# Loading the next chunk ahead of stacking, and a wait for the bias rows moved to their first use, in a convolution and wavelet kernel

## The chip, the core and the metric

The kernel runs on one core of a Trainium2 chip. The metric is the device time of one execution in microseconds (us), from the first to the last instruction and a little around them. Smaller is better.

## What is computed

Two layers with residual connections work on `x` of shape 16 x 64 x 112 x 112 in fp32 (16 images, 64 channels). Layer 0 is a group norm, a 3x3 convolution with four expert kernels, and a mix of the four whose weights come from a small attention on the pooled channels. Layer 1 is a group norm, a dual-tree wavelet transform (row and column filters), a complex two-layer channel mix on the high bands, and the inverse transform.

```python
def _gn(v, G=32, eps=1e-5): ...          # group norm over pairs of channels
x = x + _L0_conv_ref(_gn(x), conv_w, att_w1, att_w2)   # sum_k aw[b,k] * conv3x3_k(gn(x))
x = x + _L1_conv_ref(_gn(x), w1, w2, b1, b2)           # inverse(mix(forward(gn(x))))
```

The expert kernels are mixed into one 3x3 kernel per image ahead of the convolution, since the output is linear in them. The bias `b2` of the second mix becomes a rank-few image; the kernel keeps it as 16 extra rows ("bias rows") on partitions 112 to 127 of the tile `x1`, so that the matmul that adds the residual adds the bias too.

## The kernel before

All 16 images run through the same stages, one after the other; each engine has its own instruction stream and they meet only in counting semaphores.

**One image on TensorE.** `conv_bank` (L363 to L378) does 8 output rows: 30 matmuls over the stacked input `xs` (L369) and 15 over `xp` (L375); there are 14 such banks. Bank `kk` takes the PSUM slot of bank `kk - 2` and waits for `x1_sum`, which VectorE raises after it has reduced that bank (L969). Then come the column filters of unit 0 (`column_step`), and for each of the two units (p = 0 and 1, 32 channels each) `mixing` and `inverse`. `inverse` has eight steps e; in each TensorE does row matmuls (L470, L479, L484) into PSUM, ScalarE (`i_hi`, L729) and VectorE (`i_lo`, L816) evict them as two fp16 parts into `I`, and TensorE does the column matmuls from `I` (`cols_bands`, L507) and the residual (`cols_residual`, L495 and L497). VectorE writes the outputs from PSUM into `O` (L1017, `o_ready`). In p = 0 the inverse also carries the column filters of unit 1 and, ahead of its last `cols_bands`, a first `row_step` (L408) of unit 1, whose second half waits for VectorE's `t_lo`. In p = 1 the first bank of the next image's convolution (`first_bank`) is done just ahead of the last `cols_bands`; it waits for the end of VectorE's chain `a_chain`, whose last link is the second write of `wpair`.

**The next image's input.** It is read twice from memory in 7 chunks of 8 rows per half image (`load_chunk`, two DMAs of 224 KB, L258), through the two slots of `xc`. During the convolution `measure_loads` loads all seven once for the statistics; VectorE measures them (L839), one half chunk after each bank's evictions, and waits there for the load. Its last two loads (q = 7 and 8) are already chunks 0 and 1 again, for the second reading. During the inverses VectorE normalises a chunk in place at every even step e (`normalise`, L844), where it waits for the load, ScalarE casts it into one of the two slots of `xring` (`ring_hi`, L738), and GpSimd writes the low part (`ring_lo`, L1199, which raises `chunk_lo`). `ring_hi` of chunk q also waits until all eight copies of chunk q - 2 have left its slot.

**SyncE issues every DMA, in program order.** After the store of each odd step e (L296) it waits for `chunk_lo` and stacks chunk q = 4p + (e - 1)/2: four copies `xring` to `xs` (L277), four to `xp` (L282). Then it loads chunk q + 2 (L302). SyncE is thus the queue that sets the order of stores, copies and loads. On VectorE the order of an inverse step is: `normalise` (even e), `i_lo(e + 1)`, output e, and in p = 1 a piece of the attention chain. The loop's first loads for the next image (`measure_loads`) stand behind the last store.

**Setup.** SyncE stacks the seven chunks of image 0 one after the other, then issues 16 small DMAs for the bias rows (L329), and then enters the loop with `measure_loads`. TensorE waits for all 16 before its first convolution bank (L610), though only `cols_residual` reads these rows:

```python
            pe.wait_ge(S["setup_chain"], N_SETUP)
            pe.wait_ge(S["bias_rows"], 16 * 4 * EG)
            pe.wait_ge(S["consts_in"], 16 * len(late_loads))
            pe.wait_ge(S["pads"], 2)
            first_bank(0)
```

Of the kernel before, what the change touches and what calls it, by code (L numbers as in the profile page):

```python
# [25 lines left out]
EG = 4  # L26
NE = PC // EG
CH = 8
NCH = HALF // CH
# [96 lines left out]
def dynconv_dtcwt_kernel(nc, A, out):  # L126
# [8 lines left out]
    with ctx:  # L135
# [76 lines left out]
        S = {n: ctx.enter_context(nc.semaphore(n)) for n in names}  # L212
# [19 lines left out]
        SPLIT = NE // 2  # L232
# [14 lines left out]
        def straight(first, last, body, unroll=2):  # L247

            for i in range(first, last):
                body(i, (i - first) % unroll, (i - first) // unroll)  # L250

        @block.sync
        def _(sp):
            def load_chunk(n, q):

                for f in range(2):
                    c0 = (q % NCH) * CK
                    sp.dma_start(xc[64 * f:64 * f + 64, q % 2, :],  # L258
                                 xin[bass.ds(n, 1), f, :, c0:c0 + CK].rearrange("a c n -> (a c) n"))\
                      .then_inc(xc_in[q % 2], 16)  # L260

            def measure_loads(n, nn):

                for q in range(NCH + 2):
                    if q >= 2:
                        sp.wait_ge(S["bst_done"], nn * 2 * NCH + 2 * (q - 1))
                    else:
                        sp.wait_ge(S["chunk_lo"], nn * NCH - 1 + q)
                    load_chunk(n, q)

            def stack_chunk(nn, q):

                sp.wait_ge(S["chunk_lo"], nn * NCH + q + 1)
                for part in range(2):
                    for f in range(2):
                        r0 = 1 + f * HALF + q * CH
                        sp.dma_start(xs[64 * part:64 * part + 64, r0:r0 + CH, :],  # L277
                                     xring[64 * f:64 * f + 64, q % 2, part, :, :]).then_inc(xs_in[q % 2], 16)
                for odd in range(2):
                    for f in range(2):  # L280
                        m0 = (f * HALF + q * CH) // 2 + 1 - odd
                        sp.dma_start(xp[64 * odd:64 * odd + 64, m0:m0 + CH // 2, :],  # L282
                                     xring[64 * f:64 * f + 64, q % 2, 0, 1 - odd:CH:2, :]).then_inc(xs_in[q % 2], 16)

            def load_experts():
                sp.dma_start(cw, A["cw"][:, 0:(NEXP - 1) * TAPS]).then_inc(cw_in, 16)

            def store_and_split(n, u, p, after, nn):

                if p == 1:  # L290
                    sp.wait_ge(S["m1_done"], (u + 1) * NG)
                    sp.wait_ge(S["r_lo"], (u + 1) * NG)
                    load_experts()
                for e in range(NE):
                    sp.wait_ge(S["o_ready"], u * NE + e + 1)
                    sp.dma_start(outv[bass.ds(n, 1), :, e * EG + p * PC:(e + 1) * EG + p * PC, :].rearrange("a h c w -> (a h) c w"),  # L296
                                 O[:, e % 2, :, :]).then_inc(o_out[e % 2], 16)
                    q = p * SPLIT + e // 2
                    if e % 2 and q < NCH:
                        stack_chunk(nn, q)  # L300
                        if q + 2 < NCH:
                            load_chunk(after, NCH + q + 2)  # L302

            for s in range(2):
                sp.sem_inc(o_out[s], 16)

            sp.dma_start(xc[:, 0, 0:512], A["m1raw"]).then_inc(S["weights_in"], 16)
            sp.dma_start(rt[:, :, :, :].rearrange("p a b c -> p (a b c)")[:, 0:256], A["m2raw"]).then_inc(S["weights_in"], 16)
            for name in first_loads:
                sp.dma_start(k[name][:], A[name]).then_inc(S["weights_in"], 16)  # L310
            for q in range(NCH):
                for f in range(2):
                    sp.dma_start(x0[64 * f:64 * f + 64, q * CK:(q + 1) * CK], xin[0, f, :, q * CK:(q + 1) * CK])\
                      .then_inc(x0_in[q], 16)
            for name in stat_loads:
                sp.dma_start(k[name][:], A[name]).then_inc(S["stats_in"], 16)
            for name in late_loads:
                sp.dma_start(k[name][:], A[name]).then_inc(S["consts_in"], 16)
            sp.dma_start(cw_last[:], A["cw"][:, (NEXP - 1) * TAPS:NEXP * TAPS]).then_inc(cw_in, 16)
            sp.wait_ge(S["setup_chain"], N_SETUP)  # L320
            load_experts()
            sp.wait_ge(S["pads"], 1)
            for q in range(NCH):
                stack_chunk(0, q)
            sp.wait_ge(S["bias_lo"], 1)
            rows = x1w[:, 0:C * H].rearrange("p (g c h) -> p g c h", c=EG, h=H)
            for part in range(4):
                for c in range(EG):
                    sp.dma_start(rows[H + 4 * part:H + 4 * part + 4, :, c, :],  # L329
                                 bias_parts[16 * part + 4 * c:16 * part + 4 * c + 4, :, :]).then_inc(S["bias_rows"], 16)  # L330
            with sp.Fori(0, B) as b:
                nxt = (b + 1) % B
                measure_loads(nxt, b + 1)
                for p in range(UNITS):
                    store_and_split(b, b * UNITS + p, p, nxt, b + 1)
            for s in range(2):
                sp.wait_ge(xs_in[s], (B + 1) * 128 * XS_CHUNKS[s])
                sp.wait_ge(o_out[s], (B * UNITS * (NE // 2) + 1) * 16)
# [3 lines left out]
        def _(pe):  # L342
# [3 lines left out]
            def x1_channel(part, ch):  # L346
                return x1w[0:W, bass.ds((part * C + ch) * H, LW)]
# [140 lines left out]
            def cols_residual(u, p, e):  # L488

                if e >= 2:  # L490
                    pe.wait_ge(S["o_ready"], u * NE + e - 1)
                bank = F_BANKS[e % 2]
                for c in range(EG):
                    ch = p * PC + e * EG + c
                    mm(PS[:, bank, 112 * c:112 * c + 112], x1w[:, bass.ds(ch * H, LW)], k["irest"][:], start=(c == 0), stop=False,  # L495
                       skip_group_check=True)
                    mm(PS[:, bank, 112 * c:112 * c + 112], x1_channel(1, ch), k["irest"][0:W, :], start=False, stop=False,  # L497
                       skip_group_check=True)
# [23 lines left out]
            def mixing(u, p, sums, early, between):  # L522

                if p == 0:
                    pe.wait_ge(S["t_hi"], (u + 1) * NS1)
                    row_step(u, 0, lo_wait=(u + 1) * NS1)
                row_step(u, 1, banks=Z_SECOND)
                sums()
                mix1(u, p, 0, 0, False)
                row_step(u, 2, 1)  # L530
                mix1(u, p, 1, 1, True)
                early()
                mix2(u, p, 0, 0, False)
                row_step(u, 3, 3)
                mix1(u, p, 2, 0, True)
                mix2(u, p, 1, 1, True)
                between()

                def step(g, o, t):
                    row_step(u, g, g)  # L540
                    mix1(u, p, g - 1, (o + 1) % 2, True)
                    mix2(u, p, g - 2, o, True)
                straight(4, NG, step)
                mix1(u, p, NG - 1, 1, True)

                pe.wait_ge(S["rp_hi"], (u + 1) * NR)
                pe.wait_ge(S["rp_lo"], (u + 1) * NR)
                pe.wait_ge(S["tl_done"], (u + 1) * NTL)
                rows_low(u, 0)
                mix2(u, p, NG - 2, 0, True)  # L550
                mix2(u, p, NG - 1, 1, False, Y_LAST)
                rows_low(u, 1)
                pe.wait_ge(S["y_hi"], u * NG + NG - 1)
                pe.wait_ge(S["y_lo"], u * NG + NG - 1)
                cols_residual(u, p, 0)
                if p == 0:
                    column_step(u + 1, 1, 0, NEXT_BANKS[0], 0)
# [49 lines left out]
            attention_hidden(0)  # L607
            attention_logits(0)
            pe.wait_ge(S["setup_chain"], N_SETUP)
            pe.wait_ge(S["bias_rows"], 16 * 4 * EG)  # L610
            pe.wait_ge(S["consts_in"], 16 * len(late_loads))
            pe.wait_ge(S["pads"], 2)
            first_bank(0)
# [701 lines left out]
```

## Time and profile before

| | us |
|---|---|
| median of 3 runs | 3889.08 (3884.16 to 3894.86) |
| profiled execution, its own time | 3885.53 |
| its span, first to last instruction | 3883.7 |
| TensorE busy | 3455.7 (89% of the span) |
| VectorE busy | 2653.8 (68%) |
| ScalarE busy | 2056.3 (53%) |
| GpSimd busy | 1582.4 (41%) |
| mean granted TensorE clock | 0.993 of full speed |
| share of the 16 DMA engines, SyncE's queue | 26.8% |

The profile is one execution. Busy time leaves out waits, so the difference between TensorE's busy time and the span, 428 us, is what TensorE spent idle. A row of a timeline gives the start, the time of the group, the engine and line, the operation and in brackets the idle time ahead of it with what ended it. SPq is SyncE's queue; DMAs are listed there by their issue, not by their landing.

### The profile page before, as it was taken

To read this page: it belongs to the slowest core of one execution; us is meant where nothing else is said; L and a number is where in the kernel's file an instruction comes from. 1 tells how busy PE (TensorE), PEld (TensorE's weight loads), DVE (VectorE), ACT (ScalarE), POOL (GpSimd) and SP (SyncE) were. 2 spreads that over 40 slices of the span, in tenths; PEclk is the share of its full clock that TensorE was granted. 3 is DMA by queue.
4 is the path that set the end of the run, shared out by engine and by line. 5 is a ranking of instruction groups with operands and counts; after the bars stand their busy time and mean duration, and the time that the engine had idled before them with its cause. 6 is when DMAs were issued, how large, how long until landed. Compare 5 with 4: busy or idle time off the path is not lost.

```text
span 3883.7 us, 145916 instructions
## 1 busy us (share of the span) xinstructions
PE 3455.7 (89%) x59253; PEld 3045.6 (78%) x59253; DVE 2653.8 (68%) x4421; ACT 2056.3 (53%) x3740; POOL 1582.4 (41%) x1420
## 2 busy tenths in 40 slices
PE   1899998989889899989998999999898998989988
PEld 1788787887878778777787778878788787877877
DVE  4766767767677676766767676676776767767676
ACT  1563645636465463655636556364563646546365
POOL 2533534434344443434424353353443534444343
PEclk9999999999999999999999999999999999999999
DMA  5133230332303223131231313323033230322313
GB/s 126 30 76 88 67 78 21 87 76 67 83 24 96 60 67 92 37 95 39 67 97 45 90 30 76 88 67 74 26 84 80 67 83 21 98 61 67 92 34 92
DMA packets 330290, 266.90 MB, mean 69 GB/s; under 512 B 266016, under 2 KB 297648, under 8 KB 329648
## 3 DMA queue, kind: packets, MB, share of 16 engines
q1 hardware_dynamic: 329648, 257.69, 26.8%
q8 instruction: 482, 7.90, 0.9%
q14 instruction: 160, 1.31, 0.1%
HBM read 122.62 MB, written 51.38 MB: 45 GB/s over the span
## 4 chain that ended last, share of the span: by engine, by line
issue 33%; PE 28%; POOL 21%; SPq 6%; DVE 5%; DMA 3%; ACT 3%; POOLq 1%; DVEq 0%; ACTq 0%
POOL R L1195 12%; PE PS L369 10%; PE PS L375 7%; POOL TL L1214 4%; POOL RP L1205 3%; PE PS L484 3%; DMA xc<-in_x 2%; SPq L277 2%; PE PS L507 2%; SPq L282 2%; PE PS L479 1%; PE PS L470 1%; ACT zr L707 1%; ACT I L729 1%; DVE Y L816 1%
## 5 line engine op out<-in xcount | busy, mean ns | idle before, releaser
L1195 POOL TENSOR_TENSOR R<-zr,R 128x672 f16<-128x672 f32 x416 | 607.1, 1459 | 666.6 <-DVE R L987 666.6
L816 DVE TENSOR_TENSOR Y<-PS,Y 128x256 f32 (+3 forms) x896 | 456.9, 551 | 204.5 <-ACT Y L715 203.3
L369 PE MATMUL PS<-w,xs 128*128 128x192 f16 (+2 forms) x6750 | 496.6, 233 | 85.9 <-DMA x<-I 44.9
L1199 POOL TENSOR_TENSOR xring<-xc,xring 128x896 f16<-128x896 f32 x112 | 210.5, 1879 | 866.5 <-ACT xring L738 866.5
L369 PEld LDWEIGHTS PS<-w,xs 128*128 128x128 f16 x6750 | 478.4, 99 | 92.4 <-issue 51.6
L707 ACT ACTIVATE zr<-PS,b1s 128x448 f32<-128x448 f32 (+1 forms) x896 | 435.8, 539 | 204.7 <-POOL R L1195 173.4
L427 PE MATMUL PS<-zr,m1w 64*128 64x336 f16 x5376 | 464.6, 304 | 19.6 <-ACT zr L707 17.8
L980 DVE SCALAR_TENSOR_TENSOR zr<-PS,scol,zr 128x672 f16<-128x672 f32 x448 | 407.2, 912 | 98.5 <-ACT zr L699 94.6
L682 ACT CAST x<-PS 112x512 f32 (+1 forms) x224 | 131.1, 585 | 620.4 <-PE PS L375 620.4
L441 PEld LDWEIGHTS PS<-m2w,R 128*64 128x64 f16 x10752 | 224.0, 112 | 292.6 <-issue 201.4
L729 ACT CAST I<-PS 112x896 f16<-112x896 f32 x256 | 231.7, 905 | 396.1 <-PE PS L484 396.1
L484 PE MATMUL PS<-k_ihh,Y 128*128 128x112 f16 x6144 | 420.3, 213 | 0.0
L441 PE MATMUL PS<-m2w,R 128*64 128x64 f16 x10752 | 278.8, 197 | 153.5 <-DVE Y L816 77.4
L699 ACT ACTIVATE zr<-PS,scol 128x672 f16<-128x672 f32 x448 | 368.7, 824 | 77.1 <-PE PS L411 77.1
L1185 POOL TENSOR_TENSOR Y<-Y 112x512 f32<-112x512 f32 x208 | 264.0, 1269 | 312.5 <-ACT Y L688 310.5
L816 DVE TENSOR_TENSOR I<-PS,I 112x896 f16<-112x896 f32 x256 | 278.4, 1087 | 156.8 <-ACT I L729 156.5
L408 PE MATMUL PS<-k_rowf,T 112*128 112x112 f16 x1792 | 352.2, 214 | 35.4 <-DVE T L816 13.2
L715 ACT CAST Y<-PS 128x512 f32 (+1 forms) x448 | 262.1, 585 | 221.7 <-PE PS L448 209.8
L448 PE MATMUL PS<-m2w,R 128*128 128x128 f16 x5376 | 378.0, 220 | 0.0
L411 PE MATMUL PS<-k_rowf,T 112*128 112x224 f16 x1792 | 377.8, 259 | 0.0
L816 DVE TENSOR_TENSOR x<-PS,x 112x512 f32 (+1 forms) x224 | 154.6, 690 | 322.0 <-ACT Y L688 304.1
L427 PEld LDWEIGHTS PS<-zr,m1w 64*128 64x128 f16 x5376 | 229.3, 94 | 160.6 <-issue 23.5
(133 smaller groups left out, 7937.2 us busy)
## 6 DMA issues: line engine op xcount, KB each, us to landing
xc<-in_x SPq DMA_DIRECT2D x448, 224.0 KB, 3.6
xs<-xring SPq DMA_DIRECT2D x476, 114.0 KB, 2.7
out<-O SPq DMA_DIRECT2D x256, 196.0 KB, 3.3
xp<-xring SPq DMA_DIRECT2D x476, 57.0 KB, 2.2
zr<-in_cw SPq DMA_DIRECT2D x17, 864.0 KB, 4.4
Y<-in_x SPq DMA_DIRECT2D x14, 224.0 KB, 5.6
cw_last<-in_cw SPq DMA_DIRECT2D x1, 288.0 KB, 2.8
xc<-in_m1raw SPq DMA_DIRECT2D x1, 256.0 KB, 2.7
```

The source lines that it names most:

```text
L369: mm(PS[:, 6 + slot, lo * C:(hi + 1) * C], xsw[:, bass.ds((kk * ROWS + row) * WP + dx, LW)], w16[:, w0:w0 + (hi - lo + 1) * C], start=(row ...
L408: mm(o[:, 0:112], low, f[:, 112:224], start=(part == 0), stop=False, skip_group_check=True)
L411: i = mm(o[:, 112:336], high, f[:, 0:224], start=False, stop=(part == 1), skip_group_check=True)
L427: i = mm(PS[:, 2 + jj, 0:JG * RW], m1w[r, p, hp, wpart, :], mv, start=(n == 0), stop=(n == 5))
L441: mm(o1[64 * hp:64 * hp + 64], R[:, slot, dpart, jj, 0:64], m2w[:, p, wpart, 64 * hp:64 * hp + 64], start=(jj == 0 and dpart + wpart == 0) ...
L448: i = mm(o2, R[:, slot, dpart, jj, 64:192], m2w[:, p, wpart, :], start=(jj == 0 and dpart + wpart == 0), stop=(jj == 2 * JG - 1 and dpart ...
L484: i = mm(hi, Y2w[:, bass.ds(((dpart * 2 + hp) * PC + ch) * W, LW)], k["ihh"][:, f * 224 + hp * 112:f * 224 + hp * 112 + 112], start=False, ...
L699: nc.scalar.activation(Z[:, slot, 0, :, :], PS[:, banks:banks + JG, 0:ZW], ACT.Copy, scale=scol[:, p:p + 1]).then_inc(S["z_hi"], 1)
L707: ins = nc.scalar.activation(rt[:, :, :, :].rearrange("p (j q) b i -> p q j (b i)", j=JG)[:, :, :, c0:c1], PS[:, 2:4, 0:JG * RW].rearrange ...
L816: return v.tensor_tensor(o, a, b_, op)
L980: v.scalar_tensor_tensor(Z[:, slot, 1, :, :], PS[:, banks:banks + JG, 0:ZW], scol[:, p:p + 1], Z[:, slot, 0, :, :], ALU.mult, ALU.subtract ...
L1195: v.tensor_tensor(bands(slot, 1), rt[:, :, :, :], bands(slot, 0), ALU.subtract).then_inc(S["r_lo"], 1)
```

## The change

In the loop over the images SyncE's body is changed: after an odd store it waits for `chunk_lo`, issues the load of chunk q + 2, then the four copies to `xs`; the four copies to `xp` follow only after the next (even) store, and after the last store of a unit at once. In the setup the order of the copies stays as it was. TensorE's wait for the bias rows leaves the setup and stands in `mixing`, just ahead of `cols_residual(u, p, 0)`, so it is executed twice per image.

```diff
-            def stack_chunk(nn, q):
-
-                sp.wait_ge(S["chunk_lo"], nn * NCH + q + 1)
+            def stack_rows(q):
+
                 for part in range(2):
                     for f in range(2):
                         r0 = 1 + f * HALF + q * CH
                         sp.dma_start(xs[64 * part:64 * part + 64, r0:r0 + CH, :],
                                      xring[64 * f:64 * f + 64, q % 2, part, :, :]).then_inc(xs_in[q % 2], 16)
+
+            def stack_pairs(q):
+
                 for odd in range(2):
                     for f in range(2):
                         m0 = (f * HALF + q * CH) // 2 + 1 - odd
...
-                for e in range(NE):
+                def store(e):
                     sp.wait_ge(S["o_ready"], u * NE + e + 1)
                     sp.dma_start(outv[bass.ds(n, 1), :, e * EG + p * PC:(e + 1) * EG + p * PC, :].rearrange("a h c w -> (a h) c w"),
                                  O[:, e % 2, :, :]).then_inc(o_out[e % 2], 16)
-                    q = p * SPLIT + e // 2
-                    if e % 2 and q < NCH:
-                        stack_chunk(nn, q)
+
+                store(0)
+                for e in range(1, NE):
+                    store(e)
+                    q = p * SPLIT + (e - 1) // 2
+                    if q >= NCH:
+                        continue
+                    if e % 2:
+                        sp.wait_ge(S["chunk_lo"], nn * NCH + q + 1)
                         if q + 2 < NCH:
                             load_chunk(after, NCH + q + 2)
+                        stack_rows(q)
+                    if e % 2 == 0 or e == NE - 1:
+                        stack_pairs(q)
...
             for q in range(NCH):
-                stack_chunk(0, q)
+                sp.wait_ge(S["chunk_lo"], q + 1)
+                stack_rows(q)
+                stack_pairs(q)
...
                 pe.wait_ge(S["y_hi"], u * NG + NG - 1)
                 pe.wait_ge(S["y_lo"], u * NG + NG - 1)
+                pe.wait_ge(S["bias_rows"], 16 * 4 * EG)
                 cols_residual(u, p, 0)
...
             pe.wait_ge(S["setup_chain"], N_SETUP)
-            pe.wait_ge(S["bias_rows"], 16 * 4 * EG)
             pe.wait_ge(S["consts_in"], 16 * len(late_loads))
```

## Rows read from the trace of the kernel before

**Rows 1.** Who waited for whom: us in total, times, longest us.
```profile
DVE xc L844 <- DMA xc<-in_x: 124.0, 48, 5.3
...
PE PS L369 <- DMA x<-I: 44.9, 1, 44.9
...
PE PS L507 <- DVE I L816: 44.6, 48, 3.3
```

**Rows 2.** Timeline of TensorE, p = 1 inverse of the first image.
```profile
299.38 1.15 PE L507 MATMUL PS<-k_icol,I 112*128 112x112 f16 x20
302.95 1.15 PE L507 MATMUL PS<-k_icol,I 112*128 112x112 f16 x20
307.57 1.15 PE L507 MATMUL PS<-k_icol,I 112*128 112x112 f16 x20 [0.90 <-DVE I L816]
...
313.50 2.17 PE L369 MATMUL PS<-w,xs 128*128 128x64 f16 x30 [0.50 <-DVE wpair L816]
```

**Rows 3.** Timeline of VectorE, the same stretch and the image boundary.
```profile
305.68 0.74 DVE L844 TENSOR_SCALAR xc<-xc,sm 128x896 f32<-128x896 f32 x1 [2.81 <-DMA xc<-in_x]
...
318.00 0.62 DVE L1017 SCALAR_TENSOR_TENSOR O<-PS,crow 112x448 f32<-112x448 f32 x1 [3.08 <-PE PS L507]
...
325.49 0.63 DVE L839 BATCH_NORM_STATS2 bst<-xc 128x448 f32 x1 [2.23 <-DMA xc<-in_x]
```

**Rows 4.** Timeline of SyncE's queue, the same stretch.
```profile
295.61 2.45 SPq L277 DMA_DIRECT2D xs<-xring  x4
298.10 3.17 SPq L282 DMA_DIRECT2D xp<-xring  x4
301.38 1.18 SPq L258 DMA_DIRECT2D xc<-in_x  x2
...
318.97 1.13 SPq L296 DMA_DIRECT2D out<-O  x2
320.85 0.56 SPq L258 DMA_DIRECT2D xc<-in_x  x1
```

**Rows 5.** Timeline of TensorE, p = 0 inverse of the first image, its end.
```profile
232.50 0.22 PE L408 MATMUL PS<-k_rowf,T 112*128 112x112 f16 x1 [1.15 <-DVE T L816]
...
233.59 1.14 PE L507 MATMUL PS<-k_icol,I 112*128 112x112 f16 x20 [0.62 <-DVE I L816]
```

**Rows 6.** Timeline of TensorE, p = 1 inverse of the third image.
```profile
776.16 1.15 PE L507 MATMUL PS<-k_icol,I 112*128 112x112 f16 x20
...
789.62 1.15 PE L507 MATMUL PS<-k_icol,I 112*128 112x112 f16 x20
791.02 0.25 PE L369 MATMUL PS<-w,xs 128*128 128x64 f16 x3
```

**Rows 7.** Timeline of TensorE, p = 1 inverse of the last image.
```profile
3863.76 1.15 PE L507 MATMUL PS<-k_icol,I 112*128 112x112 f16 x20
...
3874.55 0.23 PE L369 MATMUL PS<-w,xs 128*128 128x64 f16 x2 [0.47 <-DVE wpair L816]
```

**Rows 8.** Window after the third image's stall: us, each engine busy, clock, DMA share, GB/s.
```profile
783.20:786.50 3.30, 3.27 (x36) 3.30 (x37) 3.27 (x4) 0.74 (x1) 2.16 (x1) 0.50 0.61 120
```

**Rows 9.** Timeline of SyncE's queue at the end of the setup.
```profile
64.21 2.60 SPq L282 DMA_DIRECT2D xp<-xring  x4
...
78.34 0.59 SPq L258 DMA_DIRECT2D xc<-in_x  x1
```

**Rows 10.** Timeline of TensorE, banks 0 and 3 of the first image.
```profile
79.70 3.60 PE L369 MATMUL PS<-w,xs 128*128 128x64 f16 x30 [44.91 <-DMA x<-I]
...
91.08 2.16 PE L369 MATMUL PS<-w,xs 128*128 128x64 f16 x30
```

**Rows 11.** The page's costliest groups: VectorE's eviction of a bank.
```profile
L816 DVE TENSOR_TENSOR x<-PS,x 112x512 f32 (+1 forms) x224 | 154.6, 690 | 322.0 <-ACT Y L688 304.1
```

**Rows 12.** Timeline of ScalarE, the ring cast of the last chunk.
```profile
306.54 0.94 ACT L738 CAST xring<-xc 128x896 f16<-128x896 f32 x1 [2.48 <-DVE xc L844]
```

**Rows 13.** The page's DMA issues: KB of each, median us from issue to landing.
```profile
xp<-xring SPq DMA_DIRECT2D x476, 57.0 KB, 2.2
```

## The prediction

> **What bounds the kernel now.** The page comes first: TensorE is busy for 89% of the span, the next engine for 68%, so the time is TensorE's work plus its idle time, and a saved wait counts only where TensorE idles for it. The list of who waited for whom says where [rows 1]. VectorE sat 124.0 us, 48 times (three per image), ahead of `normalise` for a load of `xc`. TensorE's column matmuls L507 sat 44.6 us, also 48 times, for VectorE's `i_lo`. And once TensorE sat 44.9 us in the setup for the bias rows.
>
> Next the timelines of one p = 1 inverse, to see whether the first wait makes the second. TensorE's steps are 3.57 us apart (299.38 to 302.95), and then the next L507 is late, with 0.90 us idle [rows 2]. VectorE waited 2.81 us for the load of chunk 6 just then, and `i_lo(5)` is behind that in its order [rows 3]. SyncE had had the chunk's slot free since before 295.61, but issued eight copies first and the load at 301.38 [rows 4]. So the chain is: copies, load, `normalise`, `i_lo`, column matmuls. The load is late by 301.38 - 295.61 = 5.77 us of issuing, and this is what the change takes out of its way.
>
> The same happens at the end of p = 0, where `normalise` of chunk 3 is late: the first `row_step` of unit 1 idles 1.15 us and the column matmuls behind it 0.62 us [rows 5].
>
> **The price, part by part.**
>
> *p = 1.* I measure from the column matmuls of step 4 to the next image's bank 0, because all losses of this stall fall in there: the idle time at L507, the wait of bank 0 for `wpair` (0.50 us, [rows 2]; VectorE's attention chain was pushed back too), and a slow clock. The first image takes 313.50 - 302.95 = 10.55 us, the third 791.02 - 776.16 = 14.86, the last 3874.55 - 3863.76 = 10.79 [rows 2, 6, 7]; the 16 of them sum to 190.7. Without the stall it is two steps of 3.57 and the 1.40 from the last column matmuls to bank 0 (789.62 to 791.02, [rows 6]): 8.54 us, and 16 x 8.54 = 136.6. The difference is 54.1 us.
>
> Will VectorE really be in time? The load now goes out at 295.6, right after the store of step 1. It took 305.68 - 301.38 = 4.3 us from issue to the released `normalise` [rows 3, 4], so it is there at 299.9. VectorE came to its wait at 305.68 - 2.81 = 302.87, 3.0 us later. So the wait goes altogether. What is late next is ScalarE's `i_hi(5)`: ScalarE was done with it at 306.54 - 2.48 = 304.06 [rows 12], so `i_lo(5)` starts at about 304.1 instead of one `normalise` (0.66) behind 305.68, 2.3 us earlier. `wpair` then releases bank 0 at 311.24 or so, and TensorE is ready at 302.95 + 8.54 = 311.49: no new wait, by 0.25 us.
>
> The third image shows what the clock adds. Its stall is the longest, and after it the granted clock stands at 0.50, the lower of the two levels, 1.2 GHz [rows 8]. Counting idle time alone (31.0 of the 44.6 us at L507 are this place; 3.7 are a constant 0.23 us at step 0, 9.9 the end of p = 0; and some 7 us ahead of bank 0) this part is worth 38 us; the other 16 us are matmuls at the lower clock and the short gaps. I take the 54, since no stall is left from which the clock would have to recover. The Trainium skill (TensorE: Matmul & The Clock Gate, Part 1) says the same in general: the slow clock is the idle state, and activity lifts it. By that rule the 54 stand; a reader who counts only idle rows gets the 38.
>
> *p = 0.* The 0.62 us stands in all 16 images: 9.9 us. The wait of L408 has over 0.25 us in nine images, 0.28 to 1.57, together 6.6 us; the first is shown in [rows 5]. Every load moves ahead by about the 5.8 us of its copies [rows 4], and the longest of the 48 waits is 5.3 [rows 1], so these go too. Together 16.5 us. It is passed on, since both units' chains start from these matmuls.
>
> *The image boundary.* VectorE measures the first chunk of the next image behind a wait of 2.23 us for its load, and bank 3 waits for the eviction behind that [rows 3]. This load is behind the last store. SyncE gave out the last two stores together at 318.97, although the last output was ready at 318.00 + 0.62 = 318.62 [rows 3, 4]: it was still stacking. The `xp` copies of chunk 6 now stand between stores 6 and 7, and the `xs` copies are gone by then, so SyncE should be free. This gives 0 to 1.0 us per image, and in the loop-end images nothing. I take 0.2, 3 us in all.
>
> *The start.* At first sight the moved wait frees 44.9 us. It does not, since TensorE's banks need VectorE, and VectorE's program is bank 0, measure, bank 1: it will stand at `measure`, for a load which SyncE issues behind the 16 bias DMAs, at 78.34 [rows 9], before and after the change alike. At the boundary this load was used 325.49 - 320.85 = 4.64 us after its issue [rows 3, 4], so here VectorE goes on at 83.0. Then 0.63 us for the measurement and two passes over bank 1 (about 0.65 each, the group's mean of 690 ns less overlap, [rows 11]): bank 3 starts at 84.9 instead of 91.08 [rows 10], 6.2 us earlier. After so long an idle stretch it will be a slow bank, as bank 0 was: 3.60 against 2.16 us for its first part [rows 10]. 6.2 - 1.4 = 4.8 us. Banks 0 to 2 run in the shadow of the wait.
>
> *What is added.* SyncE issues the same DMAs. A wait of TensorE per unit stands behind two others that end later; I take 0, at most 0.1 us each, 3 us. The `xp` copies of chunk q are one store later, and ScalarE's `ring_hi(q + 2)` waits for them. The tight place is chunk 4 and `ring_hi(6)`: `xs` copies 296.8 to 299.3, store 2, `xp` copies 299.8 to 302.4, landed 2.2 us later [rows 13] at 304.7. ScalarE comes there at 304.06. It casts for 0.94 us [rows 12] and is needed again for `i_hi(6)` when TensorE ends its rows, at about 306.5. So 0.9 us of cover is left. But one group of four in three takes longer to issue: 3.17 us here against 2.45 beside it [rows 4], up to 4. I take 0.4 us per image, 6 us in all (bounds 0 and 16); without cover each further microsecond would cost 16.
>
> Sum: 54.1 + 16.5 + 3 + 4.8 - 6 = 72.4 us. Against the profiled execution's 3885.5 (span 3883.7 and 1.8 around it) that is 3813.1. The median of the runs is 3.6 higher, and so the forecast is 3889.1 - 72.4 = 3816.7, say 3817 us, 1.9% less.
>
> **The rivals.**
>
> 1. *The wait goes, but half its gain is taken by the next one.* What speaks for it is the 0.9 us of cover of `ring_hi(6)` and the 0.25 us of `wpair`. If only the idle rows come back (38 + 9.9) and the cover is broken by 1 us in each image (16), the gain is about 32; in between, 50. That is 3839 to 3857. The Trainium skill has a rule on that side (DMA: Bandwidth & Descriptors, Queues, rings and completion order): each DMA engine works off its ring in order, so copies issued behind a load move behind it. By these rows the load has landed at 299.9 and the `xp` copies, which ScalarE waits for last, are issued from 299.8 on, so the rule delays only the `xs` copies, which nobody needs so soon.
> 2. *More comes back.* The clock also fell at several boundaries before bank 2 (about 1.4 us each time, as in [rows 10]), or the start gives more, because VectorE does not stand at `measure` as I think. The last chunk's copies are issued by 66.8 [rows 9], so the bank after bank 3 could start at 69 instead of one bank behind 91.08, at 94.4; that is 25 us and not 4.8. Together 3785 to 3800.
> 3. *No change.* If TensorE's idle time moved to the boundary, where bank 3 waits for the load of the next image whatever came before. Against it: that load follows the last store, which follows TensorE. 3880 to 3892.
> 4. *Slower.* ScalarE stands in order behind `ring_hi(6)`. It turns into a loss when the `xp` copies land more than 0.9 + 72/16, or 5.4 us later than worked out, because SyncE's store 2 or 4 is held by an output. A microsecond beyond that is 16 us: 3905. Nothing in the trace points there: SyncE gave out both last stores in one go [rows 4], so it is the queue that is late and not the output.
>
> **How the numbers follow.** Forecast 0.66 (its own range 3803 to 3832), rival 1 0.16, rival 2 0.11, rival 3 0.04, rival 4 0.03. About 0.3% (12 us) is what the runs can tell from no change. Faster by more: all of forecast and rivals 1 and 2, 0.93; within: 0.04; slower: 0.03. For the range I leave out the upper half of rival 1's cases and most of rival 2's: 3797 to 3844 us.
>
> **What would show it.** In the profile after: VectorE's wait for loads of `xc` ahead of `normalise` is gone from the list (under 5 us of 124); L507 keeps about 4 us of its 44.6; the interval from the column matmuls of step 4 to bank 0 is 8.5 to 9 us in every image; ScalarE shows a wait of a few us in all for `xp` copies; bank 3 of the first image starts near 85, with banks 0 to 2 well before, and VectorE waits long at its first measurement. If the interval stays above 10 us, look at `ring_hi(6)` and `wpair`. I am wrong if the load still comes late, for example because `chunk_lo` and not the copies held it; that SyncE began the copies, which need it too, at 295.61 [rows 4] speaks against that.

## The result and the profile after

The changed kernel takes 3835.18 us (median of 4 runs, 3832.3 to 3844.03) against 3887.64 for the kernel before on the same chip (4 runs, 3884.16 to 3894.86): a ratio of 0.9867 [0.9844, 0.9889], or 52.5 us less. The forecast was 3817, its range 3797 to 3844. The profiled execution of the changed kernel is its slowest (3844.03, span 3842.2), so the two profiles differ by only 41.5 us of span, and the tables below must be read with that.

**Who waited for whom**, changed kernel, as in [rows 1]: us in total, times, longest us.

```profile
DVE bst L852 <- DMA xc<-in_x: 84.6, 16, 21.5
...
PE PS L382 <- DVE bank_sum L982: 80.4, 27, 18.0
...
ACT xring L751 <- DMA xp<-xring: 44.3, 22, 6.1
DVE m0d L1133 <- issue: 43.7, 15, 3.4
...
PE PS L520 <- DVE I L829: 3.7, 16, 0.2
```

The 124.0 us of `normalise` are gone from the list altogether, the bias wait of 44.9 us too, and the column matmuls keep 3.7 us of their 44.6, a constant 0.2 us once per image. What has grown is at the image boundary, and ScalarE's wait for the `xp` copies. Here are the same four groups of the kernel before:

```profile
DVE m0d L1120 <- issue: 40.2, 15, 2.9
...
DVE bst L839 <- DMA xc<-in_x: 32.8, 15, 2.8
PE PS L369 <- DVE bank_sum L969: 27.0, 19, 2.0
...
ACT xring L738 <- DMA xp<-xring: 18.3, 5, 4.5
```

One of the 16 waits of 84.6 us is at the start, in the first image's convolution (21.5); the other 15 went from 32.8 to 63 us, and TensorE waits behind them for `bank_sum`: 53.2 us without the start's 18.0 and 9.2, where it was 27.0.

**The p = 1 inverse of the first image on TensorE**, changed kernel, answers to [rows 2].

```profile
298.14 1.15 PE L520 MATMUL PS<-k_icol,I 112*128 112x112 f16 x20
...
301.70 1.15 PE L520 MATMUL PS<-k_icol,I 112*128 112x112 f16 x20
...
305.27 1.15 PE L520 MATMUL PS<-k_icol,I 112*128 112x112 f16 x20
306.67 0.50 PE L382 MATMUL PS<-w,xs 128*128 128x64 f16 x7
...
316.49 2.17 PE L382 MATMUL PS<-w,xs 128*128 128x64 f16 x30 [2.04 <-DVE bank_sum L982]
...
321.73 2.17 PE L382 MATMUL PS<-w,xs 128*128 128x64 f16 x30 [1.76 <-DVE bank_sum L982]
```

No row has an idle time until bank 0, which now starts 306.67 - 298.14 = 8.53 us behind the column matmuls of step 4; it was 10.55. Two banks of the boundary do wait.

**SyncE's queue in the same stretch**, changed kernel, answers to [rows 4].

```profile
290.87 1.19 SPq L258 DMA_DIRECT2D xc<-in_x  x2
...
298.60 0.38 SPq L298 DMA_DIRECT2D out<-O  x1
299.09 3.60 SPq L276 DMA_DIRECT2D xs<-xring  x4
302.94 0.38 SPq L298 DMA_DIRECT2D out<-O  x1
303.37 2.62 SPq L284 DMA_DIRECT2D xp<-xring  x4
306.25 0.38 SPq L298 DMA_DIRECT2D out<-O  x1
306.74 3.69 SPq L276 DMA_DIRECT2D xs<-xring  x4
310.69 0.38 SPq L298 DMA_DIRECT2D out<-O  x1
311.11 2.61 SPq L284 DMA_DIRECT2D xp<-xring  x4
313.99 0.38 SPq L298 DMA_DIRECT2D out<-O  x1
315.13 1.28 SPq L258 DMA_DIRECT2D xc<-in_x  x2
```

Each row begins where the one before it ends, within 0.8 us. From the load at 290.87 to the next image's load at 315.13 SyncE never waits for an output: here the queue is the slowest part. VectorE wrote the last output at 311.17, and its store left at 313.99, behind the `xp` copies.

**VectorE at the same places**, changed kernel, answers to [rows 3].

```profile
297.98 0.74 DVE L857 TENSOR_SCALAR xc<-xc,sm 128x896 f32<-128x896 f32 x1
...
311.17 0.62 DVE L1030 SCALAR_TENSOR_TENSOR O<-PS,crow 112x448 f32<-112x448 f32 x1 [3.14 <-PE PS L520]
...
314.65 0.58 DVE L1133 TENSOR_SCALAR m0d<-k_diag,sm 64x64 f32<-64x64 f32 x1 [2.86 <-issue]
...
319.86 0.63 DVE L852 BATCH_NORM_STATS2 bst<-xc 128x448 f32 x1 [3.43 <-DMA xc<-in_x]
```

The last output is 6.8 us earlier than before (311.17 against 318.00), but the measurement of the next image's first chunk only 5.6 (319.86 against 325.49): its load waits at SyncE.

**By stretches.** The times between rows of VectorE (the outputs L1017 or L1030, and the reduction of bank 5, L969 or L982), summed over the images of the profiled executions:

| stretch | before | after | gain | forecast |
|---|---|---|---|---|
| start, to bank 5 of the first image | 103.18 | 100.24 | 2.9 | 4.8 |
| p = 0, output 0 to output 7, 16 times | 480.7 | 470.1 | 10.6 | } 16.5 |
| output 7 of p = 0 to output 0 of p = 1, 16 times | 892.4 | 884.6 | 7.8 | } |
| p = 1, output 0 to output 7, 16 times | 461.3 | 407.5 | 53.8 | 54.1 |
| last output to bank 5 of the next image, 15 times | 328.4 | 361.4 | -33.0 | +3 |
| all else | | | -0.6 | -6 (`ring_hi`) |

The first four rows came out near the forecast, and the 6 us counted for `ring_hi` did not appear. The boundary loses 2.2 us each time (21.89 to 24.09), where 0.2 us of gain was expected.

**The start.** TensorE's rows of banks 2 and 3 of the first image, changed kernel, answer to [rows 10]:

```profile
62.70 4.02 PE L382 MATMUL PS<-w,xs 128*128 128x64 f16 x30 [9.24 <-DVE bank_sum L982]
...
86.02 4.02 PE L382 MATMUL PS<-w,xs 128*128 128x64 f16 x30 [17.98 <-DVE bank_sum L982]
```

and VectorE's measurement ahead of it:

```profile
84.15 0.63 DVE L852 BATCH_NORM_STATS2 bst<-xc 128x448 f32 x1 [21.50 <-DMA xc<-in_x]
```

The chain is the forecast one: VectorE stands 21.5 us for a load behind the bias DMAs, bank 3 starts at 86.02 (forecast 84.9, before 91.08), and its 30 matmuls take 4.02 us instead of 2.16 (forecast 3.60). The window 86 to 90 us shows the clock at its lower level, 0.50 or 1.2 GHz, after 18 us of idle TensorE.

```profile
86.00:90.00 4.00, 3.98 (x32) 3.83 (x33) 2.22 (x4) 0.00 (x0) 1.90 (x3) 0.50 0.42 115
```

### The profile page after: what moved, and what is told of

It is laid out like the page before. It is cut to its first block, busy times and chain, and to the rows that moved or that the text cites. A ratio compares the mean times of both kernels' runs of the same rounds, so it can differ in the third digit from the quotient of the medians.

```text
span 3842.2 us, 145916 instructions
## 1 busy us (share of the span) xinstructions
PE 3447.6 (90%) x59253; PEld 3041.3 (79%) x59253; DVE 2638.3 (69%) x4421; ACT 2057.7 (54%) x3740; POOL 1578.0 (41%) x1420
## 4 chain that ended last, share of the span: by engine, by line
issue 32%; PE 27%; POOL 21%; SPq 10%; DVE 4%; ACT 3%; DMA 2%; POOLq 1%; DVEq 0%; ACTq 0%
POOL R L1208 12%; PE PS L382 10%; PE PS L388 6%; POOL TL L1227 4%; SPq L284 4%; POOL RP L1218 3%; PE PS L497 3%; SPq L276 3%; PE PS L520 2%; DMA xc<-in_x 1%; PE PS L492 1%; SPq L298 1%; PE PS L483 1%; SPq L258 1%; ACT zr L720 1%
## 5 line engine op out<-in xcount | busy, mean ns | idle before, releaser
L993 DVE SCALAR_TENSOR_TENSOR zr<-PS,scol,zr 128x672 f16<-128x672 f32 x448 | 407.5, 913 | 98.2 <-ACT zr L712 94.3
```

Source lines behind the costliest of these rows:

```text
L993: v.scalar_tensor_tensor(Z[:, slot, 1, :, :], PS[:, banks:banks + JG, 0:ZW], scol[:, p:p + 1], Z[:, slot, 0, :, :], ALU.mult, ALU.subtract ...
```

## The experiments

Two questions are open: which part of the change gives what, and what makes the boundary late. Each ratio is against the kernel before on the same chip. Its median is 3883 to 3888 us in the four series of runs, so small differences between kernels of different series are better read from the ratios.

**The bias wait alone**, on the kernel before.

```diff
+                pe.wait_ge(S["bias_rows"], 16 * 4 * EG)
                 cols_residual(u, p, 0)
...
             pe.wait_ge(S["setup_chain"], N_SETUP)
-            pe.wait_ge(S["bias_rows"], 16 * 4 * EG)
```

> Kernel before with only TensorE's wait for the bias rows moved. Theory A (the forecast's: VectorE stands at its first measurement until the load behind the bias DMAs lands): bank 3 of the first image starts near 85 to 86 us instead of 91.1, the steady part is unchanged, 3 to 5 us gained, 3883 to 3885. Rival (the whole wait is saved down to the pace of the chunk copies): 20 to 25 us, 3863 to 3867.

3878.77 against 3883.04 us, 0.9991 [0.9981, 1.0001]: 0 to 7 us of gain, 4.3 by the medians, where 3 to 5 were expected. TensorE's and VectorE's rows:

```profile
85.55 4.02 PE L369 MATMUL PS<-w,xs 128*128 128x64 f16 x30 [18.09 <-DVE bank_sum L969]
```
```profile
83.67 0.63 DVE L839 BATCH_NORM_STATS2 bst<-xc 128x448 f32 x1 [21.52 <-DMA xc<-in_x]
```

The stall of 44.9 us was a wait on top of another: take it away, and TensorE stands for VectorE, and VectorE for the load. The gain of 20 to 25 us, which rival 2 had, is excluded.

**The queue alone**: the changed kernel with the bias wait back in the setup.

```diff
-                pe.wait_ge(S["bias_rows"], 16 * 4 * EG)
                 cols_residual(u, p, 0)
...
+            pe.wait_ge(S["bias_rows"], 16 * 4 * EG)
```

> Changed kernel with the wait for the bias rows back in the setup. Theory A: all of the change but 3 us, 3836 to 3840; the intervals from the column matmuls of step 4 to bank 0 are 8.53 us in all images, the boundary is 2 us longer than in the kernel before. Rival (the early start changed the boundaries too): the boundary is back at its length of before, and the time falls by 30 us more.

3830.5 against 3883.04 us, 0.987 [0.9853, 0.9887]. Within what the runs can tell, the whole gain is the queue's. The time is 5.5 us below the 3836 to 3840 expected, and the boundary is 0.9 us longer than before (22.79), where 2 were expected. Its stretches repeat those of the changed kernel (p = 0 470.1, between 884.7, p = 1 407.3), except one: the boundaries sum to 341.8, not 361.4, although the loop is the same. So the same code loses 13 us at the boundary in one profiled execution and 33 in the other. Most of the difference is VectorE's wait for the load, which adds up to 63 us in the changed kernel and to this here:

```profile
DVE bst L852 <- DMA xc<-in_x: 49.5, 15, 4.2
```

The load itself leaves 0.6 us earlier per boundary (4.08 us behind the last output's start, 4.69 in the changed kernel). A smaller part is TensorE's clock: in the 15 boundaries it stands at its lower level for 27.3 us here and for 34.1 in the changed kernel. By the medians the boundary costs about 23 us (2.9 + 10.6 + 7.8 + 53.8 = 75.1 of gain, less the 52.5 measured), if the other stretches are as long in every execution as in the profiled ones; the two inverses and what lies between them agree within 0.2 us in these two.

**No split**: both groups of copies together again, the load still ahead of them.

```diff
                         stack_rows(q)
-                    if e % 2 == 0 or e == NE - 1:
                         stack_pairs(q)
```

> Changed kernel with all eight copies behind the load, none put off behind the next store. Theory Q (SyncE's issue time from step 1 to the last store is what sets the next image's first load, wherever the copies stand): that load comes 3.5 to 6 us behind the last output as now, time within 8 us of the changed kernel's 3835, plus at most some us for outputs that wait for their buffer. Theory P (the copies between the last two stores are what delays it): the load comes 2 to 3 us earlier, boundary back at 21.9 us, about 3800.

3825.43 us, 0.9857 [0.9836, 0.9878], no slower than the changed kernel (by the medians 10 us faster, by the ratios 4). SyncE's queue at the end of the first image:

```profile
309.32 2.61 SPq L284 DMA_DIRECT2D xp<-xring  x4
312.19 1.03 SPq L298 DMA_DIRECT2D out<-O  x2
313.98 2.60 SPq L258 DMA_DIRECT2D xc<-in_x  x4
```

The next image's load is issued 3.56 us behind the last output's start (3.02 to 4.15), against 4.69 in the changed kernel, 4.08 in the execution of the same loop above, and 2.35 before. So 0.5 to 1.1 us per boundary came from where the `xp` copies stand, and it goes with the split. The other part stays: from output 1 of p = 1 to that load SyncE takes 25.6 us, 26.3 in the changed kernel and 27.4 before, while the outputs themselves got 3.4 us faster per unit. The new price is a wait of VectorE for a free `O`:

```profile
DVE O L1029 <- DMA out<-O: 36.8, 31, 2.8
```

p = 1 takes 413.9 us instead of 407.5, the boundaries 334.9. Together that is 748.8 us, and 749.1 in the kernel with the queue alone (407.3 and 341.8). The split keeps the stores on time and makes the load late by as much; it does not pay.

**Loading the next image earlier.** The first two measuring loads of image b + 2 go into p = 1 of image b, ahead of the copies of chunks 5 and 6.

```diff
                         if q + 2 < NCH:
                             load_chunk(after, NCH + q + 2)
+                        else:
+                            load_chunk(following, q + 2 - NCH)
                         stack_rows(q)
...
-                for q in range(NCH + 2):
+                for q in range(2, NCH + 2):
...
+            for q in range(2):
+                load_chunk(1, q)
             with sp.Fori(0, B) as b:
```

> Changed kernel with the first two measuring loads of the image after issued in place of the chunk loads that steps 3 and 5 of p = 1 lack, 8 to 12 us before the boundary. Theories Q and P both: VectorE's wait at the first measurement goes (63 us in 15 boundaries), the boundary shrinks from 24.1 us to 20.5 to 22, 35 to 50 us gained over the changed kernel, 3785 to 3800. Rival (the boundary is set by VectorE's own loop end and by the slow clock at bank 2): the wait goes but the boundary stays above 23 us, 3820 to 3835.

3828.95 us, 0.9865 [0.9846, 0.9884], so 6 us better than the changed kernel by the medians, 1 by the ratios, and nothing like the 35 to 50 us that both theories expected. The waits say why:

```profile
DVE m0d L1136 <- issue: 50.7, 15, 4.0
DVE O L1033 <- DMA out<-O: 48.9, 21, 3.9
...
PE PS L385 <- DMA xs<-xring: 21.9, 6, 9.0
```

VectorE no longer waits for the load at any boundary, but now it waits for the stores, which stand behind the two added loads in the full queue; p = 1 takes 414.8 us. The boundaries, 338.2 us, are only 3.6 us shorter than in the kernel with the queue alone, although VectorE's wait of 49.5 us is gone: VectorE's idle time at the end of a turn of its loop (`m0d`) is 50.7 us where it was 43.5, TensorE waits 12.9 us for `xs` copies outside the start, and the clock stands at its lower level for 37.5 us of the boundaries (27.3 there). The rival has the time right (3820 to 3835), if not the boundary (22.5 us, not above 23), and the two things that it names are part of the cause. The cause is not the place of one load. The queue holds more issuing time than the stretch is long, and whichever entry is put first, another is late.

**Taking work out of the queue.** Two kernels test that. The first leaves out the `xp` copies of p = 1, so that the later images' convolutions read stale rows; it serves for its time only:

```diff
                     if e % 2 == 0 or e == NE - 1:
-                        stack_pairs(q)
+                        if p == 0:
+                            stack_pairs(q)
+                        else:
+                            sp.sem_inc(xs_in[q % 2], 64)
```

> Changed kernel that leaves out the copies of chunks 4 to 6 to the tile xp in the loop (12 of SyncE's 32 issues between store 1 and the next image's first load in p = 1); the convolution of the later images then reads stale rows. Theory Q (SyncE's issue time sets that load): without 9.7 us of issuing it comes 1.8 to 2 us behind the last output instead of 4.7, the boundary shrinks from 24.1 to 21 to 21.9 us, 3790 to 3802. Rival (the load's own flight and VectorE's loop end set the boundary): boundary above 23 us, time within 8 us of 3835.

3804.92 against 3884.3 us, 0.9793 [0.978, 0.9806], 3 us above the expected 3790 to 3802; the boundaries sum to 320.6 us, 21.4 each, as expected. The second lets ScalarE issue them:

```diff
-                    if e % 2 == 0 or e == NE - 1:
+                    if p == 0 and (e % 2 == 0 or e == NE - 1):
                         stack_pairs(q)
...
+                    if e % 2 and p == 1 and q < NCH:
+                        act.wait_ge(S["chunk_hi"], nn * NCH + q + 1)
+                        act.nop(nofuse=True)
+                        stack_pairs(q)
```

> Changed kernel with the copies of chunks 4 to 6 to xp issued by ScalarE instead of SyncE, four at each odd step of the p = 1 inverse. Theory Q: as if the copies were left out, 3790 to 3802, if ScalarE's idle 2.66 us per step hide their 2.6 us of issuing; what they delay of i_hi comes on top, up to 1 us per image. Rival (transfers, not the issuing, fill the queue): the load comes as late as before, about 3835.

3802.15 us, 0.9791 [0.9777, 0.9805], 33 us below the changed kernel by the medians and 30 by the ratios. SyncE's queue:

```profile
297.71 2.52 SPq L276 DMA_DIRECT2D xs<-xring  x4
300.85 3.88 SPq L298 DMA_DIRECT2D out<-O  x2
304.84 2.39 SPq L276 DMA_DIRECT2D xs<-xring  x4
307.98 4.08 SPq L298 DMA_DIRECT2D out<-O  x2
312.82 2.54 SPq L258 DMA_DIRECT2D xc<-in_x  x4
```

A row of two stores is now 3.88 or 4.08 us long, because SyncE waits inside it for the second output: the queue has room. The load follows the last output by 1.83 us (1.81 to 1.87 in all 15), and the boundaries sum to 318.9 us, or 9.5 less than even before the change. ScalarE issues the copies beside its own work:

```profile
301.69 0.91 ACT L742 CAST I<-PS 112x896 f16<-112x896 f32 x1 [1.82 <-PE PS L497]
301.74 2.61 ACTq L783 DMA_DIRECT2D xp<-xring  x4
305.25 0.91 ACT L742 CAST I<-PS 112x896 f16<-112x896 f32 x1 [2.66 <-PE PS L497]
```

Its casts stay 3.56 us apart, and p = 1 takes 407.0 us. Moving the copies is worth as much as leaving them out (3802.15 and 3804.92), so it is the issuing by SyncE that costs and not the transfer.

**The start of the early loads.** The kernel with the early loads, its first two put ahead of the setup's copies:

```diff
             load_experts()
+            for q in range(2):
+                load_chunk(1, q)
             sp.wait_ge(S["pads"], 1)
...
-            for q in range(2):
-                load_chunk(1, q)
             with sp.Fori(0, B) as b:
```

> Kernel e4 with the first two measuring loads of image 1 issued ahead of the setup's chunk copies instead of behind the bias rows. Theory A of the forecast (this load alone holds VectorE, and so bank 3): VectorE's wait of 21 us at the first measurement goes and the start is set by the chunk copies, the eviction of bank 5 of the first image comes at 76 to 82 us instead of 99.6, 17 to 23 us less than e4's 3829, that is 3806 to 3812. Rival: the start is held by ScalarE's ring casts or the bias rows, and gains under 8 us.

3816.72 us, 0.9823 [0.9805, 0.9841], 12 us below its parent, where 17 to 23 were expected; bank 5 of the first image comes at 85.58 us, not at 76 to 82. VectorE's next wait is for the third load, which is still behind the bias DMAs:

```profile
84.45 0.63 DVE L855 BATCH_NORM_STATS2 bst<-xc 128x448 f32 x1 [6.06 <-DMA xc<-in_x]
```

SyncE issues those 16 from 68.28 on:

```profile
68.28 11.05 SPq L344 DMA_DIRECT2D x<-I  x16
79.86 15.83 SPq L258 DMA_DIRECT2D xc<-in_x  x8
```

**Both**: this kernel with ScalarE's `xp` copies (the two diffs above).

> e6 and e7 together: SyncE has room again, so the two hoisted loads delay no store. Theory Q: VectorE waits neither for a load at the first measurement nor for a store of O, boundary 20.5 to 21.5 us, start 20 us earlier, 3765 to 3782. Rival (hoisting gives nothing since the boundary is VectorE's loop end): 3775 to 3785, the same as e6 less the start.

3791.35 us, 0.9759 [0.9746, 0.9773], above the ranges of both the theory (3765 to 3782) and its rival. About 10 us of the expected gain are missing; some 5 of them are the start, which got 14.5 us shorter than in the kernel with ScalarE's copies alone and not 20. The boundary takes 20.9 us, as expected. The waits for loads and for `O` are gone except for one each, 6.9 us at the start and 1.0 us.

What is left at the boundary is VectorE's idle time ahead of its first instruction of a new turn of its loop, 39.1 us in 15, which no semaphore explains.

**The bias DMAs issued by ScalarE**, four between each two of its casts in the setup:

```diff
+                if 2 <= q < 6:
+                    for c in range(EG):
+                        act.dma_start(rows[H + 4 * (q - 2):H + 4 * (q - 2) + 4, :, c, :],
+                                      bias_parts[16 * (q - 2) + 4 * c:16 * (q - 2) + 4 * c + 4, :, :])\
+                            .then_inc(S["bias_rows"], 16)
```

> Kernel e8 with the 16 DMAs of the bias rows issued by ScalarE between its ring casts of the setup, where it waits some 4.3 us each time, instead of by SyncE after the chunk copies. In e7 the third measuring load stood behind them at 79.9 us and held VectorE 6 us at measurement 5 of the first image. Theory Q: that load goes out near 68.5, the wait goes, the start is 5 to 9 us shorter, 3782 to 3787. Rival (the chunk copies alone set the start): no difference to e8's 3791.

3783.25 against 3886.21 us, 0.9746 [0.9723, 0.9769]: 8 us below its parent by the medians, 5 by the ratios, whose intervals overlap. In the profiled executions the start is 4.0 us shorter (81.62 against 85.58). The measuring loads are issued from 69.82 on, and VectorE waits for none of them. Bank 2 of the first image now waits for `xp` copies instead, 3.2 us longer than it waited for VectorE in the parent:

```profile
64.85 3.52 PE L379 MATMUL PS<-w,xs 128*128 128x64 f16 x30 [12.47 <-DMA xp<-xring]
```

**VectorE's loop with two images per turn.**

```diff
-            with dve.Fori(0, B) as b:
+            def dve_image(b):
...
+            with dve.Fori(0, B // 2) as tt2:
+                for half in range(2):
+                    dve_image(tt2 * 2 + half)
```

> Kernel e9 with two images in one turn of VectorE's loop, so that its idle 2.6 us at the end of a turn come at 7 of the 15 boundaries only. Theory L (in e8 nothing but this loop end holds bank 2, 1.8 to 2 us of TensorE per boundary): 8 boundaries of 20.5 us shrink to 18.5 to 19, 10 to 16 us gained, 3769 to 3776. Rival (the longer program costs as much in fetching its instructions): within 4 us of e9.

3763.18 us (3762.76 to 3766.48), 0.9687 [0.9667, 0.9708], 20 us below its parent where 10 to 16 were expected. In the profiled executions it is 16 us, 12.4 of them at the boundaries (315.8 to 303.4). The idle time at the loop's end halves in count, from 15 to 7:

```profile
DVE m0d L1150 <- issue: 18.8, 7, 2.8
```

This is the fastest version: 3.1% below the kernel before, 72 us below the changed one.

## Why the prediction came out as it did

The time lay in the range, 18 us above the forecast; one step failed, and one term beside it was mis-sized. That it lay in the range was in part luck. The forecast's own range was 3803 to 3832, and only the upper part added for rival 1, whose links did not come true, takes in 3835; and the 6 us put down for `ring_hi`, of which next to nothing came, hid a part of what the boundary lost.

- *p = 1, 54.1 us.* Right: 53.8. In 12 of the 16 images the interval is 8.52 or 8.53 us, the longest is 8.77 (forecast 8.54). That settles idle rows against the whole interval: 38 us would have been the sum of the idle rows, and the other 16, matmuls at the lower clock among them, came back too. Between outputs 0 and 7 of p = 1 the clock stood at its lower level for 27.3 us in all 16 images together before, and for none after, which at half the speed is an estimated 13.7 of the 16 us. So the rule in "TensorE: Matmul & The Clock Gate", Part 1, of the Trainium skill, under which the 54 stood, agrees with the trace.
- *p = 0, 16.5 us.* Right: 10.6 + 7.8 = 18.4.
- *The start, 4.8 us.* Right in its chain (VectorE stands at `measure`, bank 3 near 85 and slow), and 1.9 us too much: the first measuring load was issued at 79.70, where 78.34 had been taken over, and the slow bank took 4.02 us and not 3.60. The bias wait alone gave 0 to 7 us.
- *`ring_hi`, -6 us.* Its wait did grow, from 18.3 us in 5 to 44.3 in 22, 24.9 us of it in 17 waits inside the loop, where there had been none. TensorE's intervals show about 0.5 us of it in all. The four images whose interval is longer than 8.53 us are those with the four longest of these waits (2.39 to 2.59 us); waits up to 2.28 us cost nothing. So the cover was about 2.3 us and not the 0.9 worked out, and this term was mis-sized.
- *The image boundary, +3 us.* This is the step that failed: "the `xs` copies are gone by then, so SyncE should be free". They were not gone. In the first image the `xs` copies of chunk 6 are issued from 306.74 to 310.43, store 6 only behind them at 310.69, the `xp` copies from 311.11 to 313.72, and store 7 at 313.99, 2.2 us after the last output was ready. The term was not +3 but -23 by the medians (-33 in the profiled execution, -13 in that of the same loop with the bias wait put back).

What I left out was the sum of the queue. The changed kernel issues as much as before, and its p = 1 outputs come every 3.57 us. From output 1 to the next load SyncE needs 8.36 us for twelve `xs` copies, 9.67 for twelve `xp` copies, 1.5 for a chunk's loads and 2.85 for the stores, which with the gaps makes 26.3; the outputs 1 to 7 take 21.6 us after the change. Before it the queue was as full (27.4 us), but the outputs took 25.0 us themselves. Of the 3.4 us that they gained, the load gained only 1.1; the other 2.3 were taken again at the next place where someone waits for SyncE. The Trainium skill has this case in "Perfetto Trace Analysis", What "DMA-bound" means: the issuing engine's track is one solid run of DMA slices. SyncE's rows above are that, and its remedy, to spread the DMAs over the engines that can issue (DMA Optimizations), is what gave the 33 us. "DMA: Bandwidth & Descriptors" of the Trainium skill, Issuing engines are not separate DMA queues, calls the time saved so "usually small relative to the DMA itself". For one copy the trace agrees: an `xp` copy takes 0.62 us to issue and lands 2.5 us after its issue. But twelve of them were 9.7 us of issuing per image, and taking them from SyncE gave about 2 us per image.

Of the rivals, 1 (3839 to 3857) comes as near to the 3835 measured as the forecast's own range does, and lies on the other side of it, but by other links: `ring_hi` took about 0.5 us and `wpair` nothing. Rival 3's place, bank 3 waiting for the next image's load, is where the loss is, but for about three tenths of the gain (23 of 75 us) and not for all. Rival 2 is excluded at the start. In rival 4 the stores were to be held by the outputs; it was the other way round.

That the queue is the cause is shown: leaving copies out or giving them to ScalarE moves the load to 1.83 us behind the last output and gives 30 to 33 us, while a new order within the queue gives 6 to 10 us at most by the medians, 1 to 4 by the ratios. That the split delays the load by 0.5 to 1.1 us is shown by its removal. Of the 20 us by which the boundary differs between two executions of the same loop, some 14 are VectorE's wait for the load; why SyncE's queue and the load were slower in one of them is not settled.

## What to carry to other kernels

When a reordering of a queue removes a stall, add up the issuing time of that queue over the shortened stretch: once the other engines run on time, it may be longer than the stretch, and then any order only chooses who waits. Then move issuing to an engine with room, not entries within the queue. And of a long wait at the start ask first what the engine that it waits beside is waiting for.

## What the runs showed of the hardware

- Issuing a copy between tiles takes SyncE 0.60 us (`xs`) and 0.62 us (the strided `xp`) at the median; a store takes 0.32 before and 0.37 in the changed kernel. In about one group of four in three it takes 0.5 to 1.5 us longer.
- ScalarE's DMA issues lie beside its computing: 2.61 us of issuing between casts at 301.69 and 305.25 did not shift either.
- The end of a turn of VectorE's long outer loop costs 2.5 to 2.9 us before the change and 2.6 to 3.4 after it without any semaphore's wait, and up to 4.1 us where two more loads stand in SyncE's full queue. Halving the turns saved 20 us by the medians. What fills this time is not shown.
- The copies behind a load land later: the `xs` copies took 3.3 us from issue to landing where they had taken 2.7, with next to no effect on the path.
